# A third score bank, and the last value tile behind the first unit's scores, in a fused cross-attention kernel

### Which function is being tuned?

```python
q = (hidden_states @ Wq + bq).reshape(b, s, NH, HD).transpose(0, 2, 1, 3)
k = (encoder_hidden_states @ Wk + bk).reshape(b, se, NKV, HD).transpose(0, 2, 1, 3)
v = (encoder_hidden_states @ Wv + bv).reshape(b, se, NKV, HD).transpose(0, 2, 1, 3)
...
q = _rmsnorm(q, qn_w)
k = _rmsnorm(k, kn_w)
scores = jnp.einsum('bhsd,bhed->bhse', q, k) * scale
scores = scores + attention_mask[:, None, :, :]
probs = jax.nn.softmax(scores.astype(jnp.float32), axis=-1).astype(q.dtype)
out = jnp.einsum('bhse,bhed->bhsd', probs, v)
```

### What was edited?

The list at the head of each part is put in another order. Score 10 goes up before the seventh key tile (K7), score 11 goes before score 4, and V7 goes behind the exponentials of unit 0. The copies of a value tile out of PSUM become a letter of their own, R, which stands right behind V for tiles 0 to 6, and behind T1 and H1 for tile 7. The bank of the keys' projection, `ps_k`, which is free once the part's last key tile is normed, serves scores 4 and 7 (in rank 8 and 11) as a third bank; each score waits for the last score in its own bank.

```diff
-FIRST_SCORES = (0, 8, 1, 9, 2, 3, 4, 5, 6, 7, 10, 11, 12, 13)
+FIRST_SCORES = (0, 8, 1, 9, 10, 2, 3, 11, 4, 5, 6, 7, 12, 13)
+SCORE_BANK = {8: 2, 9: 0, 10: 1, 11: 2}
...
+def score_bank(n):
+    return SCORE_BANK.get(n, n % 2)
+
+
+def bank_taken(n):
+    return max((k for k in range(n) if score_bank(k) == score_bank(n)), default=None if score_bank(n) == 2 else n - 2)
...
-    late_first = ("C6 K5 X4 S0 V4 C7 S8 K6 X5 S1 V5 S9 K7 X6 S2 V6 S3 X7 V7 S4 E0 S5 E1 S6 E2 S7 E3 S10 S11 S12 T0 H0 "
-                  "A0 S13 T1 H1 B0")
-    late = ("C6 K5 Qb0 X4 S0 V4 Qc0 Qd0 C7 S8 K6 Qe0 Qf0 Qb1 X5 S1 V5 Qc1 Qd1 S9 K7 Qe1 Qf1 X6 S2 V6 S3 X7 V7 Qg0 S4 "
-            "E0 S5 E1 S6 E2 S7 E3 S10 S11 S12 T0 H0 A0 S13 T1 H1 B0 Qg1")
+    late_first = ("C6 K5 X4 S0 V4 C7 S8 K6 X5 S1 V5 S9 S10 K7 X6 S2 V6 S3 X7 S11 S4 E0 S5 E1 S6 E2 S7 E3 V7 S12 T0 H0 "
+                  "A0 S13 T1 H1 R7 B0")
+    late = ("C6 K5 Qb0 X4 S0 V4 Qc0 Qd0 C7 S8 K6 Qe0 Qf0 Qb1 X5 S1 V5 Qc1 Qd1 S9 S10 K7 Qe1 Qf1 X6 S2 V6 S3 X7 S11 "
+            "Qg0 S4 E0 S5 E1 S6 E2 S7 E3 V7 S12 T0 H0 A0 S13 T1 H1 R7 B0 Qg1")
...
+                if word[0] == "V" and word != "V7":
+                    order.append(("R", part, int(word[1:])))
...
+        s_banks = (ps_s[0], ps_s[1], ps_k)
...
-                    if n >= 2:
-                        pe.wait_ge(scored, n - 1)
+                    rank = score_rank(i)
+                    if bank_taken(rank) is None:
+                        pe.wait_ge(ssq_done, (part + 1) * ET)
+                    elif n >= 2:
+                        pe.wait_ge(scored, part * SCORES + bank_taken(rank) + 1)
...
-                elif what == "V":
+                elif what == "R":
```

More of the change, by code:

```diff
@@ L612, in _ @@
                         pe.wait_ge(kT_lo_done, part * ET + (c + 1) * (ET // ECH))
-                    if n >= 2:
-                        pe.wait_ge(scored, n - 1)
+                    rank = score_rank(i)
[3 more added lines that the diff above has]
+                        pe.wait_ge(scored, part * SCORES + bank_taken(rank) + 1)
                     for k, (a, b) in enumerate(((0, kT_hi), (0, kT_lo), (1, kT_hi))):
-                        last = nc.tensor.matmul(ps_s[n % 2][:, :], q[:, unit % 2, a, r * P:(r + 1) * P],
+                        last = nc.tensor.matmul(s_banks[score_bank(rank)][:, :], q[:, unit % 2, a, r * P:(r + 1) * P],
                                                 b[:, u // QT, c * BANK:(c + 1) * BANK],
@@ L968, in _ @@
                     nc.vector.tensor_tensor_reduce(
-                        out=p[:, u % 2, r, c * BANK:(c + 1) * BANK], in0=ps_s[n % 2][:, :],
+                        out=p[:, u % 2, r, c * BANK:(c + 1) * BANK],
+                        in0=s_banks[score_bank(score_rank(i))][:, :],
                         in1=mask_sb[:, u % QT, c * BANK:(c + 1) * BANK], scale=-1.0,
```

### What does the profiler show before the change?

The page is one execution under the profiler, slowest core; times in us unless marked ns, Lnnn a source line. Parts: engine busy times, 40 slices in busy tenths (PEclk is TensorE's granted clock), DMA queues, the critical chain, the costliest instruction groups (busy, mean ns, idle before and its releaser), DMA issues. The chain is left out here.

```text
span 899.3 us, 14754 instructions; the slowest of 8 cores (892.3 to 899.3 us)
## 1 busy us (share of the span) xinstructions
PE 849.2 (94%) x4902; PEld 675.6 (75%) x4926; DVE 617.0 (69%) x1456; ACT 492.1 (55%) x1016; POOL 416.4 (46%) x478
## 2 busy tenths in 40 slices
PE   7989999999999999989999999899999999999897
PEld 6767777777787777777877777778777778777785
DVE  4765688888656788786577888865778777752433
ACT  3454288777342787764427877743365566621411
POOL 2447138885446289874461988843610010010012
PEclk9989999999999999999999999999999999999989
DMA  8615023233110233222012232231112221220720
GB/s 228 217 59 209 15 88 100 91 98 92 63 47 30 77 92 103 77 88 101 24 53 76 77 108 87 65 112 36 42 53 71 71 71 48 70 96 1 233 97 7
DMA packets 42203, 75.83 MB, mean 84 GB/s; under 512 B 4560, under 2 KB 16848, under 8 KB 41104
## 3 DMA queue, kind: packets, MB, share of 16 engines
q1 hardware_dynamic: 42128, 74.89, 26.8%
HBM read 64.26 MB, written 10.62 MB: 83 GB/s over the span
## 5 line engine op out<-in xcount | busy, mean ns | idle before, releaser
L616 PE MATMUL x_ps_s<-x_kT_hi,x_q 128*128 128x512 f32 x512 | 213.5, 421 | 14.6 <-DVE x_max_new L968 12.0
L983 DVE TENSOR_TENSOR x_pT_lo<-x_ps_pT,x_pT_hi 128x512 fp32r<-128x512 f32 x256 | 175.8, 688 | 66.1 <-ACT x_pT_hi L806 64.4
L806 ACT CAST x_pT_hi<-x_ps_pT 128x512 fp32r<-128x512 f32 x256 | 149.2, 584 | 122.0 <-PE x_ps_oT L641 114.5
L629 PE MATMUL x_ps_pT<-all_ident,all_p 128*128 128x128 f32 x1024 | 154.1, 273 | 4.3 <-DVE x_pT_lo L983 4.3
L629 PEld LDWEIGHTS x_ps_pT<-all_ident,all_p 128*128 128x128 f32 x1024 | 126.2, 141 | 40.5 <-DVE x_pT_lo L983 9.8
L791 ACT ACTIVATE all_p<-all_p,x_max_new 128x1024 f32<-128x1024 f32 x128 | 147.4, 1152 | 5.7 <-DVE x_max_new L968 5.7
L616 PEld LDWEIGHTS x_ps_s<-x_kT_hi,x_q 128*128 128x128 f32 x512 | 96.6, 189 | 42.9 <-DVE x_max_new L968 11.0
L641 PE MATMUL x_ps_oT<-x_pT_hi,x_v_hi 128*128 128x512 f32 x256 | 121.7, 476 | 2.3 <-ACT x_oT L812 2.3
L968 DVE CUSTOM_DVE_ANT_0 all_p<-x_ps_s,all_mask,x_max_mid 128x512 f32<-128x512 f32 x128 | 94.6, 743 | 15.8 <-PE x_ps_s L616 15.8
L641 PE MATMUL x_ps_oT<-x_pT_lo,x_v_hi 128*128 128x512 f32 x256 | 101.1, 395 | 0.0
L641 PE MATMUL x_ps_oT<-x_pT_hi,x_v_lo 128*128 128x512 f32 x256 | 100.9, 394 | 0.0
(11 more groups left out here) (224 smaller groups left out, 1735.7 us busy)
## 6 DMA issues: line engine op xcount, KB each, us to landing
x_q<-q_dram SPq DMA_DIRECT2D x30, 512.0 KB, 3.9
all_tw<-in_ffn_w SPq DMA_DIRECT2D x48, 256.0 KB, 2.9
x_c_in<-in_context SPq DMA_DIRECT2D x32, 256.0 KB, 3.3
ternary_dram<-x_tr SPq DMA_DIRECT2D x48, 128.0 KB, 2.9
all_p<-in_Wq SPq DMA_DIRECT2D x4, 1024.0 KB, 13.1
q_dram<-x_q SPq DMA_DIRECT2D x8, 512.0 KB, 3.1
all_mask<-in_mask SPq DMA_DIRECT2D x8, 512.0 KB, 6.2
x_c_in<-in_Wo SPq DMA_DIRECT2D x8, 512.0 KB, 3.6
```

The source lines that it names most:

```text
L616: last = nc.tensor.matmul(ps_s[n % 2][:, :], q[:, unit % 2, a, r * P:(r + 1) * P], b[:, u // QT, c * BANK:(c + 1) * BANK], start=(k == 0), ...
L629: last = nc.tensor.transpose(ps_pT[n % 2][:, r * P:(r + 1) * P], p[:, u % 2, r, e * P:(e + 1) * P], ident[:, :])
L806: nc.scalar.copy(pT_hi[:, n % 2, :], ps_pT[n % 2][:, :]).then_inc(pT_hi_done, 1)
L983: nc.vector.tensor_tensor(pT_lo[:, n % 2, :], ps_pT[n % 2][:, :], f32(pT_hi[:, n % 2, :]), ALU.subtract).then_inc(pT_lo_done, 1)
```

### What were the times without the change?

| | us |
|---|---|
| median of 3 runs | 901.31 |
| lowest to highest | 900.35 to 902.54 |
| the profiled execution | 901.38 |
| its span on the profiled core (slowest of 8) | 899.3 |
| spans of the 8 cores | 892.3 to 899.3 |
| TensorE matmuls busy | 849.2 (94%) |
| VectorE busy | 617.0 (69%) |
| ScalarE busy | 492.1 (55%) |
| GpSimd busy | 416.4 (46%) |

### Did it help?

Run time stayed within half a per cent, down by 0.49%.

| | before | after |
|---|---|---|
| median of 20 runs each, us | 902.53 | 897.90 |
| ratio, 95% interval | | 0.9951 [0.9933, 0.9969] |
| head of parts 1 to 3, us | 41.61 | 40.14 |
| first eight steps of parts 0 to 2, us | 14.47 | 14.62 |
| the same of part 3, us | 14.01 | 14.00 |

The account below looks back on a forecast made before the run. TensorE was taken as the limit (94% of the span), with ScalarE's exponentials ending near it. A gain of 1.1 us per part, 4.4 over four, less 0.6 for late value copies, gave 897.5 us, between 895.3 and 900.8.

Parts of the forecast that it names:

- TensorE loses 2.0 us per part to two banks, and that can be won: Head of each part, score 4 to first transpose: about 2.0 us lost to VectorE's score pass, 1.4 booked as waits; winnable.
- A new wait of about 0.9 us for the last key copy: Before score 4: the last value tile no longer covers the key copies, score 11 only 0.72 us; about 0.9 us wait.
- TensorE and the exponentials reach the first transpose together: End of the head: TensorE near 662.0, exponentials near 661.8, so first transpose at about 662.0 instead of 663.09 us.
- 0.6 us in all for the late copies of the value tile: First steps of the parts: copies fall between the first two steps' copies and the next exponential; 0.6 us taken off.
- 1.1 us per part: Head of each part: first transpose at about 662.0 instead of 663.09 us, a gain of 4.4 us over four parts.
- a longer wait there as a risk: Last key transpose: score 10's pass delays the norm; with late value copies this eats 1.6 us per part, about 903.3 us.

### Why was the prediction right, and where its sizes were off?

**The main cause.** The change gains because the twelve matmuls of the last value tile now run while ScalarE makes the four exponentials of unit 0, and scores of unit 1, drawn ahead, do what the tile did before: they give TensorE work up to the first score that needs the last keys. The head of a part, from ScalarE's last copy of transposed probabilities in one part to its first in the next, fell from 41.61 to 40.14 us. With the new order over the old two banks it was 40.50, so 1.11 of the 1.47 us are the order's. Both halves of the order are needed. With the value tile moved alone, over two banks, the head was 42.3 us or more even at full clock: the first score then waited 1.40 us for the key copy. With the scores drawn ahead alone it was 42.2 us at full clock and 42.7 on most cores: the first transpose then waited 2.95 us for the fourth exponential. Both kernels were slower than before, by 0.6% and 0.9%, a part of it through a lower TensorE clock. Of the two scores one does most of it: with score 10 put back behind the value tile, and score 11 alone ahead, the head was 40.37.

How the value tile moved alone would do with three banks was not run. Its two bank waits book 0.76 us at full clock, so without them its head would, by estimate, be near 41.5 us: close to the old head and far from 40.14.

**"TensorE loses 2.0 us per part to two banks, and that can be won": the time was lost there, but the bank alone did not win it.** With the third bank in the old order the bank waits were gone and the first transpose waited 1.60 us for the exponentials instead; the head fell by 0.10 us and the time by nothing measurable (ratio 0.9990, interval 0.9973 to 1.0006). In the old order two limits ended at nearly the same moment, the seven scores with their waits (the first transpose began at 663.09 us) and the chain of four exponentials (done at 662.80), and lifting one left the other. Within the new order the bank is worth 0.36 us per part in the trace; the run times are too coarse to show it.

**"A new wait of about 0.9 us for the last key copy": right.** It is booked with 0.77 us.

**"TensorE and the exponentials reach the first transpose together": right.** It waits 0.16 us for the last exponential. From score 4 to that transpose 6.5 us were forecast and 6.67 measured; the first exponential began 1.98 us after score 4, where 1.7 were forecast.

**"0.6 us in all for the late copies of the value tile": about right.** The first eight steps of parts 0 to 2 became 0.14 to 0.15 us longer each, 0.4 in sum, and those of part 3 not at all. With the copies put ahead instead, these steps cost 0.19 us more still, and 0.35 more in part 3, so their place behind the first steps is the better one.

**The term that was mis-sized: 1.1 us per part, where the head gave 1.47.** The sum let the last key transpose wait as before and put score 4 later by the 0.72 us of the score drawn ahead; the forecast named a longer wait there as a risk, since a score pass now stands ahead of the last key tile's norm. It went the other way: the wait of 0.52 us vanished in parts 1 to 3. Counted from the last probability copy of the part before, that transpose began at 30.62 us before and at 30.64 after, with one score more ahead of it, and score 4 began at 32.77 where the forecast puts it at 33.4. Nothing in the forecast names a reason for this, so this part of the gain was luck.

Before, the first of the norm's four squares on VectorE began 0.37 us into a GpSimd operation of the ternary weights and took 0.96 us. One score, 0.7 us, pushed the norm back to that operation's end, and the square took 0.30. With score 10 put behind the value tile instead, the square took 0.96 us again, the wait was 0.52 us again and the head 40.37. The page "SBUF — State Buffer" of the Trainium skill (section "Who interferes with whom") says that a VectorE instruction with two inputs in SBUF contends with a GpSimd instruction that reads SBUF, that the ports which they share are an exclusive lock, and that issue order decides who blocks. The square reads its operand twice from SBUF, and the trace agrees: before the change it ends at 649.33 us, just behind the GpSimd operation's end at 649.17. No run tries the port apart. The overlap itself is well shown: in the traces of all eight kernels, over all cores, 352 squares begin with more than 0.15 us left of a GpSimd operation that reads SBUF, and every one of them ends 0.15 to 0.16 us behind it, after 0.57 to 1.14 us. The 247 squares that begin under a GpSimd memset, which only writes, take 0.30 to 0.34 us, as the undisturbed ones do.

**The sum.** Forecast were 3.8 us. The trace gives 1.47 - 0.15 in parts 1 and 2, 1.47 in part 3, and in part 0, from the first score pass to the first probability copy, 0.7 to 1.3 us less on most cores, and 0.15 more in its first steps: 4.7 to 5.3 us in all. The runs give 4.4 (2.8 to 6.0). The measured 897.9 us lie 0.4 above the 897.5 forecast, which started from a median of 901.31 where the larger set of runs has 902.53. So it is in part luck that the time came this close: a higher start and a larger gain offset each other.

### What carries over to other kernels?

When an engine waits for a buffer at a place where another engine's chain ends at the same time, take away the buffer wait on paper and look for what would be waited for next: here 1.4 us of booked bank waits turned into 1.6 us of waiting for exponentials. What helped then was independent work, moved from a place where less work can cover the latency into the chain that nothing else fills. Here the two moves had to be made together, since each by itself opened a wait larger than it closed. Small changes are best read on a stretch inside the trace that repeats to a few hundredths of a microsecond, not on spans that carry a start varying by several.

### What did the runs show of the hardware?

A wait of TensorE could cost more than its length, through the clock. Moving the value tile alone left TensorE waiting 0.52 and then 1.40 us within 2.6 us. On core 3 the granted clock was 0.50 just behind that (1.2 instead of 2.4 GHz) and full again only some 3.4 us later. Of the 24 heads of parts 1 to 3 on the eight cores, 13 lost the clock in this way and took 43.3 to 43.95 us, and 11 kept it and took 42.3 to 42.7. With the scores ahead alone, around a wait of 2.95 us, the clock fell to 0.50 in 23 of the 24 places. A wait of 1.6 us, in the old order with three banks, some 10 us behind one of 0.52, left it at 1.00 in all 24. So two kernels that were expected within 2 us and about 3 us above the kernel before came out near 5.5 and 8 us above it. What decides between the heads that lost the clock and those that kept it behind the same waits stays open.

The slow square above is the other surprise: 0.96 against 0.30 us for the same 128 x 128 operation, by when a GpSimd operation happened to begin.
